# Output projection with high and low weights side by side, and residuals in two additions

### What is the reference?

```python
y = y.reshape(y.shape[0], y.shape[1], D_INNER)          # D_INNER = 384
y = _rmsnorm(y * jax.nn.silu(z), ssm_norm_w)
return y @ out_proj_W                                    # 384 x 192
...
res = x + _mamba2(_rmsnorm(x, norm1_w), in_proj_W, ...)
h = _rmsnorm(res, norm2_w)
return jax.nn.gelu(h @ mlp_W1, approximate=False) @ mlp_W2
```

### What was edited?

The high and low weights of the projection become two halves of one tile. Of each chunk, one product of the high activations with both halves (384 columns) and one of the low activations with the high weight (192 columns) take the place of three products of 192. The sum lies in 384 columns of the bank, and VectorE adds both halves, each with the row's scale, one after the other.

```diff
-        out_h = sb("out_h", [P, IC, D], F32R)
-        out_l = sb("out_l", [P, IC, D], F32R)
+        out_both = sb("out_both", [P, IC, 2, D], F32R)
+        out_h, out_l = out_both[:, :, 0, :], out_both[:, :, 1, :]
...
                 v.scalar_tensor_tensor(res[0:m, k, :], TILE_BANK[k][0:m, 0:D], ss3[0:m, k:k + 1],
-                                       xln[0:m, k, :], ALU.mult, ALU.add).then_inc(res_done, 1)
+                                       xln[0:m, k, :], ALU.mult, ALU.add).then_inc(res_half, 1)
+                dve.wait_ge(res_half, k + 1)
+                v.scalar_tensor_tensor(res[0:m, k, :], TILE_BANK[k][0:m, D:2 * D], ss3[0:m, k:k + 1],
+                                       res[0:m, k, :], ALU.mult, ALU.add).then_inc(res_done, 1)
...
-                dst = TILE_BANK[k][0:m, 0:D]
+                both, high = TILE_BANK[k][0:m, 0:2 * D], TILE_BANK[k][0:m, 0:D]
                 for c in range(IC):
-                    mm(dst, yz_h[:, c, t0:t0 + m], out_h[:, c, :], start=(c == 0), stop=False)
-                    mm(dst, yz_h[:, c, t0:t0 + m], out_l[:, c, :], start=False, stop=False)
-                    ins = mm(dst, yz_l[:, c, t0:t0 + m], out_h[:, c, :], start=False, stop=(c == IC - 1))
+                    pair = out_both[:, c, :, :].rearrange("p a n -> p (a n)")
+                    mm(both, yz_h[:, c, t0:t0 + m], pair, start=(c == 0), stop=False)
+                    ins = mm(high, yz_l[:, c, t0:t0 + m], out_h[:, c, :], start=False, stop=(c == IC - 1))
                 ins.then_inc(out_done, 1)
```

More of the change, by code:

```diff
@@ L288, in build @@
         ss3_sum, ss3_most, ss3_base = sem("ss3_sum"), sem("ss3_most"), sem("ss3_base")
-        out_done, res_done, ss4_done = sem("out_done"), sem("res_done"), sem("ss4_done")
+        out_done, res_half, res_done, ss4_done = sem("out_done"), sem("res_half"), sem("res_done"), sem("ss4_done")
         up_done, up_used = sem("up_done"), sem("up_used")
```

### Where does the old version spend its time?

One profiled execution on the slowest core, in us unless ns is written; L12 is line 12 of the kernel. 1 busy time (PEld: TensorE's weight loads), 2 busy tenths in 40 slices (PEclk: granted clock), 3 DMA queues, 4 the chain that ended last, 5 costly groups with the idle time before them and its releaser, 6 DMA issues.

```text
span 149.2 us, 2908 instructions
## 1 busy us (share of the span) xinstructions
PE 140.2 (94%) x972; PEld 128.1 (86%) x972; DVE 112.1 (75%) x304; ACT 96.9 (65%) x232; POOL 36.1 (24%) x72
## 2 busy tenths in 40 slices
PE   7999999998779979998989998999999999999991
PEld 2889889887679968997977897899999999999990
DVE  0056997997795577679947779999887777797763
ACT  3035886899766969196158959747969494949400
POOL 7442496297038619110020030000000000000000
PEclk9999999999999999999999999999999999999999
DMA  4999940000000000000000307396160604100012
GB/s 133 384 407 405 399 180 0 2 2 7 0 0 0 0 4 0 0 0 0 0 7 0 106 30 296 94 271 197 49 185 4 185 2 131 54 0 0 4 47 72
DMA packets 6029, 13.63 MB, mean 91 GB/s; under 512 B 672, under 2 KB 1784, under 8 KB 6016
## 3 DMA queue, kind: packets, MB, share of 16 engines
q1 hardware_dynamic: 6016, 13.47, 26.6%
HBM read 13.00 MB, written 0.46 MB: 90 GB/s over the span
## 4 chain that ended last, share of the span: by engine, by line
PE 67%; DVE 18%; ACT 7%; issue 3%; DMA 2%; POOL 1%; DVEq 0%; ACTq 0%
PE bank L1500 15%; PE bank L1262 8%; PE bank L1501 7%; PE bank L1302 5%; PE bank L1306 4%; PE bank L1303 4%; PE bank L1304 4%; PE bank L1305 4%; PE bank L1333 3%; DMA pt<-in_patches_a 2%; DVE hid_l L1059 2%; PE bank L1274 2%; DVE hid L1129 2%; ACT hid L719 1%; PE bank L1471 1%
## 5 line engine op out<-in xcount | busy, mean ns | idle before, releaser
L1500 PE MATMUL bank<-e,hid_h 128*128 128x384 f32 (+1 forms) x120 | 34.7, 357 | 0.1
L719 ACT ACTIVATE hid<-bank,w_e 128x256 f32<-128x256 f32 (+1 forms) x48 | 23.4, 501 | 11.3 <-PE bank L1306 10.0
L1501 PE MATMUL bank<-e,hid_l 128*128 128x192 f32 (+1 forms) x120 | 30.1, 251 | 0.0
L757 ACT CAST hid_h<-hid 128x256 fp32r<-128x256 f32 (+1 forms) x48 | 19.6, 431 | 6.6 <-DVE hid L1129 6.6
L1500 PEld LDWEIGHTS bank<-e,hid_h 128*128 128x128 f32 (+1 forms) x120 | 21.2, 177 | 1.5 <-DVE hid_l L1137 0.4
L1137 DVE TENSOR_TENSOR hid_l<-hid,hid_h 128x256 fp32r<-128x256 f32 (+1 forms) x48 | 21.1, 451 | 0.7 <-ACT hid_h L757 0.6
L1501 PEld LDWEIGHTS bank<-e,hid_l 128*128 128x128 f32 (+1 forms) x120 | 21.5, 180 | 0.0
L1129 DVE TENSOR_TENSOR hid<-hid,pt 128x256 f32<-128x256 f32 (+1 forms) x36 | 16.0, 454 | 7.3 <-ACT hid L719 7.2
L1302 PE MATMUL bank<-xa_h,e_h 128*128 128x256 f32 (+1 forms) x48 | 14.9, 311 | 0.4 <-ACT hid L719 0.4
L1303 PE MATMUL bank<-xa_l,e_h 128*128 128x256 f32 (+1 forms) x48 | 14.2, 296 | 0.0
L1305 PE MATMUL bank<-xc,e_h 128*128 128x256 f32 (+1 forms) x48 | 14.2, 295 | 0.0
(11 more groups left out here) (235 smaller groups left out, 348.2 us busy)
## 6 DMA issues: line engine op xcount, KB each, us to landing
w_e<-in_first SPq DMA_DIRECT2D x8, 385.5 KB, 4.7
w_e<-in_second SPq DMA_DIRECT2D x8, 288.0 KB, 2.9
pt<-gate_rows SPq DMA_DIRECT2D x6, 288.0 KB, 4.7
pt<-in_patches_a SPq DMA_DIRECT2D x3, 448.0 KB, 4.3
pt<-in_patches_b SPq DMA_DIRECT2D x2, 480.0 KB, 6.5
w_m<-in_mlp SPq DMA_DIRECT2D x1, 768.0 KB, 10.6
w_in<-in_in_x SPq DMA_DIRECT2D x1, 642.0 KB, 8.1
w_m<-in_mlp SPq DMA_DIRECT2D x1, 576.0 KB, 9.2
```

The source lines that it names most:

```text
L719: a.activation(hid[:, chunk, t0:t0 + m], bk[:, 0:m], ACT.Gelu, bias=bias)\
L757: a.copy(hid_h[:, s * HC + c, t0:t0 + m], hid[:, s * HC + c, t0:t0 + m]).then_inc(hid_hi, 1)
L1500: mm(both, hid_h[:, chunk0 + c, t0:t0 + m], pair, start=start and c == 0, stop=False)
L1501: ins = mm(high, hid_l[:, chunk0 + c, t0:t0 + m], w[:, c, 0, :], start=False, stop=stop and c == chunks - 1)
```

### How long did it take before?

| what | value |
|---|---|
| time, median of 3 runs | 150.2 us (150.17 to 150.3) |
| the profiled execution's own time | 150.89 us |
| its span, first to last instruction | 149.2 us |
| TensorE matmuls busy | 140.2 us (94%) |
| VectorE busy | 112.1 us (75%) |
| ScalarE busy | 96.9 us (65%) |
| GpSimd busy | 36.1 us (24%) |
| granted TensorE clock, mean | 1.0 of full speed |

### What was predicted before the run?

The prediction took the order of end passes from engine to engine as the bound where the change acts, though TensorE is busy 94% of the span. 150.2 + 0.7 (second half) + 0.35 (first half) gave about 151.25 us, between 150.6 and 151.8.

### Did it help?

New time over old: 1.0129, so slower.

The changed kernel took 152.31 us (median of 4, 151.92 to 152.39); the kernel before, on the same chip, 150.25 us. The ratio is 1.0129, with a 95% interval of 1.0108 to 1.0150. A second sample of the same kernel (5 executions, and 17 of the kernel before) gave 1.0091 (1.0076 to 1.0106), 151.95 against 150.51 us. The forecast was 151.25 us, with 151.8 us as its upper end.

A forecast was written before the change was run, and what follows sets the result against it.

The forecast's parts named there:

- the direction: The whole kernel: the change was expected to make it slower, at a chance of 0.85.
- each block saves about 0.15 us: TensorE's projection: three wide and narrow pairs take 0.87 us against about 1.0 us; 0.75 us for five blocks, mostly ending in waiting.
- nothing downstream gives anything back: After the delays in both halves: nothing downstream has room to give the loss back, as the chain stays full.
- The rival: MLP ups and later blocks have hidden slack, first blocks' savings carry through: 150.1 us; chances 0.06 faster, 0.09 within 0.2%.
- the first half: Tiles 0 and 1: two more additions delay the second squares, which GpSimd waits for before its power; 0.35 us left.
- 0.74 us for two more additions: VectorE, first half: two residuals take 0.74 us, so one more addition costs about 0.37 us and two 0.74 us.
- 0.25 us of slack ahead of the second square: First half, where GpSimd waits for the second squares before its power: slack of about 0.25 us takes away some delay.
- the shorter first block: First half, TensorE's projection: the first block of products is 0.15 us shorter, which takes away some of the additions' delay.
- the second half: Tiles 2 to 4: ScalarE's squares wait for VectorE's residuals, 0.7 us later for the MLP's first activation and TensorE.
- three residuals of 0.74 us: VectorE, second half: the last residual ends some 2.2 us after the first's start; its squares begin at 2.25 us, formerly 1.55.

### Why was the prediction wrong?

**What the loss is.** The five extra additions are it. With the additions alone, beside the old products, the kernel lost 1.03% (152.03 us), and in its trace 1.56 us between the first projection and the MLP's fourth product group, the first that waits for ScalarE. The whole change lost 1.57 us there in a trace at full clock. With the new products alone the kernel lost 0.35%, 0.25 us in the trace, by a collision of VectorE and GpSimd that does not occur in the whole change: the GpSimd sum that took 0.73 us in the one took 0.43 us in the other. The additions hold up ScalarE's sums of squares, which stand ahead of GpSimd's power and the transposes in the first half and of the MLP's first activation in the second.

**Right: the direction, and the route.** It was forecast that the loss goes through the squares in both halves, that each block saves about 0.15 us, and that nothing downstream gives anything back. A wide and a narrow product together took 0.29 us as forecast (three of them 0.87 us, where nine old ones take 1.0; that makes 0.13 us a block, which the forecast rounded up to 0.15), and behind the MLP's fourth product group the rest took 93.0 us in both traces. The rival, that slack under these delays would absorb them and the first blocks' savings carry through to 150.1 us, did not show.

**Wrong in size: the first half, 0.35 us forecast, 0.68 us measured.** The forecast took 0.74 us for two more additions, and from it 0.25 us of slack ahead of the second square and 0.15 us for the shorter first block of products. Two of these steps failed. The first: "the shorter first block (0.15 us)" was taken off. It frees nothing. GpSimd's sums of squares, not the projection, set when the first power is ready, and the power (47.05 to 47.76 us after the change) releases the first residual at 47.79: from the first projection to the first residual it is 3.56 us before and after. The second: an addition was priced at 0.37 us, half of two independent ones, and two more at 0.74 us. But the second addition of a residual waits for the first one's result and starts 0.45 us behind it, and the next residual 0.34 us after that: 0.79 us from one residual to the next, and 0.86 us to the end of the last. From the start of the first residual to the end of the second it was 0.74 us before and is 1.65 us after (47.79 to 49.44), 0.9 us more and not 0.74. The slack of about 0.25 us that was taken off was there: the second square began 1.01 us behind the first residual's start before (48.09 to 49.10) and 1.68 us after (47.79 to 49.47), 0.67 us later.

**Wrong in size: the second half, 0.7 us forecast, 0.90 us measured.** The forecast put three residuals of 0.74 us ahead of the last square, which was to start 2.25 us after the first residual; it started 2.45 us after it (54.20 to 56.65), where it had started 1.55 us after it. Three residuals in two additions end 2.4 us after the start of the first, not 2.2: it is the same underpriced addition.

**What is left.** With the change in tiles 0 and 1 alone the trace lost 0.67 us (151.08 us), with the change in tiles 2 to 4 alone 0.90 us (151.44 us). Together that is 1.57 us, or about 151.8 us, the upper end of the range. A second sample of the changed kernel gave a ratio of 1.0091, which is 1.4 us. The first sample, 152.31 against 150.25 us, gave 2.06 us, and the intervals of the two ratios do not overlap. Of the rest, 0.2 us in the first sample's profiled execution is the lower TensorE clock from 54.3 to 57.5 us, and 0.3 us lies ahead of the change: the first projection began at 44.23 us there and at 43.90 us in the second sample's trace. Executions of the first sample at full clock were no shorter than the one at the lower clock as a group (152.39 and 151.92 us beside 152.32), so what made that sample 0.4% slower than the other stays open.

### What carries over to other kernels?

An operation that was split in two dependent ones cost more than twice the interval of independent ones (0.45 us for the dependent step, 0.34 for the independent one): take the pair's price from a pair in the same kernel that waits in the same way. When an engine is made faster, ask first whether the next wait ends on that engine at all; here TensorE's saving fell wholly into waits (0.65 us for VectorE at 50.07, 0.23 us for GpSimd at 51.77), since a side chain (sums of squares) set the pace, and the whole change lost as much as the additions alone. And where a consumer works through a series, compare its interval with the producer's: at 0.55 us a square and 0.35 us a residual ScalarE was the limit, at 0.79 us VectorE became it. The first square then began 0.46 us later behind its residual's start (0.91 us, 54.20 to 55.11, where it was 0.45 us), one more addition, and each of the other two lost the excess of VectorE's interval over ScalarE's, 0.22 us: together the 0.90 us.

### What was not expected of the hardware?

Shorter products made the kernel slower by 0.35% when they were alone, 0.25 us in the trace. They moved a VectorE subtraction of two SBUF operands 0.03 us ahead of a GpSimd sum that it had followed by 0.11 us; the sum then took 0.73 us instead of 0.41, and the subtraction 0.49 instead of 0.65. In both kernels the one that started first was the short one. With the old products for tile 1 alone, the sum started first again and took 0.42 us.

TensorE's granted clock dropped to its lower level for some microseconds in single executions. In the changed kernel it was 0.51 from 54.3 to 57.5 us, after waits of 0.65 us (for VectorE, at 50.07) and 0.89 us (at 54.32, where the first products at the long interval begin); in the kernel with the new products for all tiles but one, it was 0.57 between 48 and 52 us, though TensorE had been busy without a gap from 46 to 48 us. Most other executions of both kernels had a mean clock of 0.996 or more; a trace of the changed kernel at full clock has the same waits of 0.65 and 0.89 us. The two waits do not by themselves bring it down.
